# Metaformer block on eight cores: the last groups' layers 1 and 2 in other PSUM areas and orders, and GpSimd for the middle of four posts

## The diff under test

Group 13 (the last) gets layer 1's part 0 in the upper half of bank p2 and part 2 in ph0, so part 0 no longer waits for `yt_out` of group 12; its part 2 is computed ahead of part 1, each part is copied out by an instruction of its own, and layer 2 is cut into three products for parts 0 and 2 and two products for part 1. ScalarE takes `h0_out` part 2 of group 13 before `yt_out` of group 12. `roots` in steps 17 and 18 stands right behind the two copies of conv2. Parts 1 to 4 of the post of groups 6 to 9 go to GpSimd, and VectorE's order of posts in steps 20 to 24 is another: the posts of groups 9 and 10, then those of 11 and 12, are interleaved, with part 0 of group 12 behind part 3 of group 11. The same numbers are computed.

```diff
 N_POST = 8
+POOL_POSTS = (6, 7, 8, 9)
...
-        def layer1_rows(c):
-            bank, first, n = ((p1, 0, 2 * P), (pm, 2 * P, 2 * P), (pm, P, P))[c]
+        def layer1_rows(g, c):
+            if g == GROUPS - 1:
+                bank, first, n = ((p2, 2 * P, 2 * P), (pm, 2 * P, 2 * P), (ph0, 0, P))[c]
+            else:
+                bank, first, n = ((p1, 0, 2 * P), (pm, 2 * P, 2 * P), (pm, P, P))[c]
             return bank[0:UNITS * U1, first:first + n]
...
-                    if c == 0 and g >= 1:
+                    if c == 0 and 1 <= g < GROUPS - 1:
                         pe.wait_ge(yt_ready, g)
-                    if c == 1 and g >= 1:
+                    if c == (2 if g == GROUPS - 1 else 1) and g >= 1:
                         pe.wait_ge(h1_ready, 2 * g)
...
                     for p in range(2):
-                        last = nc.tensor.matmul(layer1_rows(c), l1_sb[:, p], h0_sb[:, c, n * p:n * p + n],
+                        last = nc.tensor.matmul(layer1_rows(g, c), l1_sb[:, p], h0_sb[:, c, n * p:n * p + n],
                                                 start=(p == 0), stop=(p == 1))
                     last.then_inc(h1_psum, 1)
+                def layer2_last(c):
+                    g = GROUPS - 1
+                    if c == 0:
+                        pe.wait_ge(h1_ready, 2 * g + 2)
+                        pe.wait_ge(yt_ready, g)
+                    else:
+                        pe.wait_ge(h1_ready, 2 * g + 3)
+                    for n, b in ((0, 0), (0, 1), (2, 2)) if c == 0 else ((1, 0), (1, 1)):
+                        w = l2_sb[:, 2 * b + (n if b < 2 else 0)]
+                        last = nc.tensor.matmul(pyt[YROWS * b:YROWS * (b + 1)], w, h1_sb[:, H1_COL[n] + P * (b % 2):H1_COL[n] + P * (b % 2) + P],
+                                                start=(n != 1), stop=(n != 0), skip_group_check=True)
+                    if c == 1:
+                        last.then_inc(yt_psum, 1)
...
                         at(step - 9, GROUPS, outputs)
+                        at(step - 8, GROUPS, layer1, 2)
                         at(step - 8, GROUPS, layer1, 1)
                     elif step == LAST_CONV + 3:
-                        at(step - 9, GROUPS, layer1, 2)
-                        at(step - 9, GROUPS, layer2)
+                        layer2_last(0)
+                        layer2_last(1)
                         at(step - 9, GROUPS, outputs)
...
-                    bank, first, lo, n = ((p1, 0, 0, 2 * P), (pm, P, 2 * P, 3 * P))[part]
-                    act.wait_ge(h1_psum, 3 * g + (1, 3)[part])
+                    if g == GROUPS - 1:
+                        bank, first, lo, n = ((p2, 2 * P, 0, 2 * P), (ph0, 0, 2 * P, P), (pm, 2 * P, 3 * P, 2 * P))[part]
+                        act.wait_ge(h1_psum, 3 * g + part + 1)
+                    else:
+                        bank, first, lo, n = ((p1, 0, 0, 2 * P), (pm, P, 2 * P, 3 * P))[part]
+                        act.wait_ge(h1_psum, 3 * g + (1, 3)[part])
                     if g >= 1:
...
                         at(step - 5, GROUPS, h2_out)
+                        at(step - 1, GROUPS + BEHIND, roots)
                         at(step - 9, GROUPS, h1_out, 1)
                         at(step - 8, GROUPS, h0_out, 0)
-                        at(step - 1, GROUPS + BEHIND, roots)
                         at(step - 9, GROUPS, yt_out)
...
                         at(step - 8, GROUPS, h0_out, 1)
+                        at(step - 8, GROUPS, h0_out, 2)
                         at(step - 9, GROUPS, yt_out)
-                        at(step - 8, GROUPS, h0_out, 2)
                         at(step - 8, GROUPS, h1_out, 0)
+                        at(step - 8, GROUPS, h1_out, 1)
+                        at(step - 8, GROUPS, h1_out, 2)
                     elif step == LAST_CONV + 3:
-                        at(step - 9, GROUPS, h1_out, 1)
                         at(step - 9, GROUPS, yt_out)
...
                     last.then_inc(z_ready, 1)
+                def post(g):
+                    v = g % RING
+                    k = N_POST * (g // 2)
+                    done = post_steps[g % 2]
+                    chosen, on = both[:, g % 2], active[:, g % 2]
+                    pool.wait_ge(pick_steps, N_PICK * (g + 1))
+                    nc.gpsimd.tensor_tensor(ysel[:, g % 2], chosen[:, :, :, 0], chosen[:, :, :, 1], ALU.add).then_inc(done, 1)
+                    pool.wait_ge(done, k + 1)
+                    nc.gpsimd.tensor_scalar(yclip[:, g % 2], ysel[:, g % 2], 0.0, float(NIBBLE - 1), ALU.max, ALU.min).then_inc(done, 1)
+                    pool.wait_ge(done, k + 2)
+                    nc.gpsimd.tensor_scalar(yround[:, g % 2], yclip[:, g % 2, :, 0:2], ROUND, ROUND - 1.0, ALU.add, ALU.subtract).then_inc(done, 1)
+                    pool.wait_ge(done, k + 3)
+                    nc.gpsimd.tensor_tensor(target[:, g % 2], yround[:, g % 2], on[:, :, None].to_broadcast([P, NJ, 2]), ALU.mult).then_inc(done, 1)
...
                         at(step - 7, GROUPS, base_pool, 1)
+                        post(6)
+                    elif step == DRAINS + 1:
+                        at(step, GROUPS + BEHIND, scales)
+                        for part in range(2):
+                            base_pool(8, part)
+                        post(7)
+                        for part in range(2):
+                            base_pool(9, part)
+                    elif step == DRAINS + 2:
+                        at(step, GROUPS + BEHIND, scales)
+                        for part in range(2):
+                            base_pool(10, part)
+                        post(8)
+                        for part in range(2):
+                            base_pool(11, part)
                     else:
                         at(step, GROUPS + BEHIND, scales)
-                        if step < DRAINS + 3:
-                            for part in range(2):
-                                base_pool(2 * step - 22, part)
-                            for part in range(2):
-                                base_pool(2 * step - 21, part)
-                        else:
-                            at(step - 5, GROUPS, base_pool, 0)
-                            at(step - 5, GROUPS, base_pool, 1)
+                        if step == DRAINS + 3:
+                            post(9)
+                        at(step - 5, GROUPS, base_pool, 0)
+                        at(step - 5, GROUPS, base_pool, 1)
...
+                    if g in POOL_POSTS and 0 < part < 5:
+                        return
                     if part == 0:
                         dve.wait_ge(y_psum, g + 1)
+                        if g - 2 in POOL_POSTS:
+                            dve.wait_ge(done, k)
                         nc.vector.tensor_tensor(chosen, py[:, 0:NJ * YSTEP].rearrange("p (t n) -> p t n", n=YSTEP)[:, :, 0:NOUT].rearrange("p t (a s) -> p t a s", s=2),
...
                         at(step - 12, GROUPS, post, 7)
+                        at(step - 12, GROUPS, post, 8)
                     elif step == LAST_CONV + 2:
                         at(step - 3, GROUPS + BEHIND, inverse, 0)
-                        at(step - 13, GROUPS, post, 8)
                         at(step - 3, GROUPS + BEHIND, inverse, 1)
-                        at(step - 12, GROUPS, post, 1)
+                        at(step - 11, GROUPS, post, 0)
                         at(step - 3, GROUPS + BEHIND, inverse, 2)
-                        at(step - 12, GROUPS, post, 2)
                         at(step - 3, GROUPS + BEHIND, inverse, 3)
-                        at(step - 11, GROUPS, post, 0)
                         at(step - 8, GROUPS, features, 0)
...
                         at(step - 8, GROUPS, features, 6)
-                        at(step - 12, GROUPS, post, 3)
                         at(step - 11, GROUPS, post, 1)
-                        at(step - 12, GROUPS, post, 4)
+                        at(step - 12, GROUPS, post, 5)
                         at(step - 11, GROUPS, post, 2)
-                        at(step - 12, GROUPS, post, 5)
+                        at(step - 12, GROUPS, post, 6)
                         at(step - 11, GROUPS, post, 3)
-                        at(step - 12, GROUPS, post, 6)
+                        at(step - 12, GROUPS, post, 7)
                         at(step - 11, GROUPS, post, 4)
-                        at(step - 12, GROUPS, post, 7)
-                        at(step - 11, GROUPS, post, 5)
                         at(step - 12, GROUPS, post, 8)
-                        at(step - 11, GROUPS, post, 6)
-                    elif step == LAST_CONV + 3:
-                        at(step - 12, GROUPS, post, 7)
-                        at(step - 11, GROUPS, post, 0)
-                        at(step - 12, GROUPS, post, 8)
-                        at(step - 11, GROUPS, post, 1)
-                        at(step - 11, GROUPS, post, 2)
-                        at(step - 11, GROUPS, post, 3)
```

(22 more changed lines are left out.)

## What the kernel has to compute

```python
x = x + conv_ref(ln_c(x), ...)      # 1x1 128->64, bn, relu; 3x3 grouped 64->64, bn, relu; 1x1 64->128, bn; relu(h + identity)
t = to_tokens(x)
t = t + ffn_ref(ln_t(t), Wa, ba, Ws, bs)

def ffn_ref(x):                      # for each token of 128 numbers
    # four nibbles are decoded by argmax(x[base:base+16] > 0.5), two positions hold them as features
    y_add = pipeline(x_ge, Wa, ba)   # three layers 40 -> 40 -> 40 -> 40, relu after the first two
    y_sub = pipeline(x_ge, Ws, bs)
    y = where(m_add, y_add, where(m_sub, y_sub, x_ge))
    res_lo = clip(round(y[..., 0, 25]), 0, 15); res_hi = clip(round(y[..., 1, 25]), 0, 15)
    oh_lo = one_hot(res_lo, 16) * active; oh_hi = one_hot(res_hi, 16) * active
    carry = (round(y[..., 1, last]) > 0.5) * active
    x[32:48] += 2 * oh_lo; x[36:52] += 2 * oh_hi; x[40] += carry
    return x
```

## Baseline

| | |
|---|---|
| median of 3 runs | 170.93 us (170.51 to 171.24) |
| profiled execution, its own time | 170.79 us |
| its span, slowest core | 169.0 us (cores 167.5 to 169.0) |
| busy in the span | PE 150.9, DVE 148.5, ACT 114.4, POOL 103.5 us |
| chain that ended last | PE 58%, DVE 13%, ACT 12%, issue 6%, DMA 5%, POOL 4% |
| granted TensorE clock | 0.995 on the slowest core, 0.986 to 0.996 on all |
| stores | 14 of 448 KB, median 2.5 us from issue to landing |

### Profiler output for the unedited kernel

The page is one execution under the profiler, slowest core; times in us unless marked ns, Lnnn a source line. Parts: engine busy times, 40 slices in busy tenths (PEclk is TensorE's granted clock), DMA queues, the critical chain, the costliest instruction groups (busy, mean ns, idle before and its releaser), DMA issues.

```text
span 169.0 us, 4398 instructions; the slowest of 8 cores (167.5 to 169.0 us)
## 1 busy us (share of the span) xinstructions
PE 150.9 (89%) x1420; PEld 95.1 (56%) x1420; DVE 148.5 (88%) x642; ACT 114.4 (68%) x227; POOL 103.5 (61%) x231
## 2 busy tenths in 40 slices
PE   7988899895899999999999999999989898987850
PEld 3444445544275775747476775847555665766630
DVE  0577697999999799999999999997969997999982
ACT  3147966875788878787878978788754646466620
POOL 8759714470709578492938659394908986596500
PEclk9999999999999999999999999999999999999997
DMA  4667625415050502234260405022220202002354
GB/s 135 163 181 245 168 65 139 107 61 164 2 168 0 150 13 59 98 138 138 109 167 16 152 4 162 6 113 55 109 52 8 104 2 109 4 2 109 132 232 181
DMA packets 6726, 16.98 MB, mean 100 GB/s; under 512 B 944, under 2 KB 2992, under 8 KB 6704
## 3 DMA queue, kind: packets, MB, share of 16 engines
q1 hardware_dynamic: 6560, 16.56, 31.7%
q10 hardware_dynamic: 144, 0.15, 0.4%
HBM read 7.13 MB, written 6.42 MB: 80 GB/s over the span
## 4 chain that ended last, share of the span: by engine, by line
PE 58%; DVE 13%; ACT 12%; issue 6%; DMA 5%; POOL 4%; ACTq 0%; POOLq 0%; DVEq 0%
PE p L411 14%; PE pm L481 11%; PE p L481 8%; PE p L428 5%; PE pt L367 5%; DMA x_sb<-x_dram 5%; PE ph L468 4%; PE p L386 4%; ACT zt_sb L606 4%; PE p L498 3%; POOL z_sb L818 3%; DVE stats L920 3%; ACT h_sb L632 2%; PE pt L512 2%; ACT yt_sb L681 1%
## 5 line engine op out<-in xcount | busy, mean ns | idle before, releaser
L804 POOL TENSOR_SCALAR o_sb<-o_sb,rs_sb 128x128 f32<-128x128 f32 x98 | 49.2, 515 | 3.1 <-DVE feat L1012 3.0
L818 POOL TENSOR_SCALAR z_sb<-x_sb,rs_sb 128x128 f32<-128x128 f32 x60 | 35.5, 604 | 2.7 <-POOL rs_sb L792 2.7
L411 PE MATMUL p<-win,late_sb 128*32 128x448 f32 x336 | 34.2, 539 | 0.0
L788 POOL TENSOR_SCALAR rs_sb<-stats 128x14 f32<-128x14 f32 x19 | 4.5, 239 | 48.2 <-DVE rs_sb L966 48.1
L428 PE MATMUL p<-w_sb,h_sb 128*64 128x128 f32 x392 | 24.5, 276 | 3.5 <-ACT h_sb L632 3.2
L632 ACT ACTIVATE h_sb<-p,bn_bias,bn_scale 64x448 f32<-64x448 f32 x28 | 20.2, 722 | 8.6 <-PE p L411 8.2
L920 DVE BATCH_NORM_STATS2 stats<-x_sb 128x6 f32<-128x256 f32 x56 | 21.5, 413 | 4.9 <-DMA x_sb<-x_dram 4.9
L428 PEld LDWEIGHTS p<-w_sb,h_sb 128*64 128x64 f32 x392 | 21.1, 137 | 7.6 <-ACT h_sb L632 7.6
L665 ACT ACTIVATE h_sb<-ph 123x512 f32<-123x512 f32 (+1 forms) x38 | 19.9, 524 | 6.9 <-PE ph L468 6.2
L481 PE MATMUL pm<-h_sb,late_sb 123*126 123x256 f32 (+1 forms) x112 | 22.3, 335 | 0.0
L620 ACT ACTIVATE win<-p,bn_bias,bn_scale 64x448 f32<-64x448 f32 x28 | 20.2, 723 | 2.7 <-PE p L386 2.2
(11 more groups left out here) (95 smaller groups left out, 246.6 us busy)
## 6 DMA issues: line engine op xcount, KB each, us to landing
out_dram<-o_sb SPq DMA_DIRECT2D x14, 448.0 KB, 2.5
x_sb<-x_dram SPq DMA_DIRECT2D x13, 448.0 KB, 3.8
win<-win SPq DMA_DIRECT2D x24, 114.0 KB, 2.3
late_sb<-late_dram SPq DMA_DIRECT2D x1, 544.0 KB, 6.2
win<-win SPq DMA_DIRECT2D x4, 85.5 KB, 2.2
x_sb<-x_dram SPq DMA_DIRECT2D x1, 256.0 KB, 3.7
x_sb<-x_dram SPq DMA_DIRECT2D x1, 192.0 KB, 3.8
early_sb<-early_dram ACTq DMA_DIRECT2D x1, 145.0 KB, 3.8
```

The lines of the kernel that those rows point to most:

```text
L411: last = nc.tensor.matmul(p2[32 * b:32 * b + 32, 0:NH].rearrange("p (k a) -> p k a", k=NK), v2_sb[:, h, dx + 1, HALF * o:HALF * o + HALF], ...
L804: last = nc.gpsimd.tensor_scalar(o_sb[:, v, j], o_sb[:, v, j], rs_sb[:, w, 2, NJ + j:NJ + j + 1], rs_sb[:, w, 1, NJ + j:NJ + j + 1], ALU.m ...
L818: last = nc.gpsimd.tensor_scalar(z_sb[:, v, j], x_sb[:, v, j], rs_sb[:, v, 0, j:j + 1], rs_sb[:, v, 1, j:j + 1], ALU.mult, ALU.add)
```

## On the chip

About level: a run takes 0.38% less time than it did.

The changed kernel takes 170.25 us (median of 13 runs, 169.97 to 170.63), the kernel before, run beside it, 170.79 us (13 runs, 170.51 to 171.87). The ratio is 0.9962, with a 95% interval of 0.9948 to 0.9977: faster by 0.4%, that is 0.65 us by the ratio and 0.54 us by the medians.

The account below looks back on a forecast made before the run. Network chain's savings of 0.43, 0.10 and 0.38 us sum to 0.9, but VectorE, busy with groups 11 and 12 until 163.2 us, bounds it: group 13's post starts 0.4 us earlier. Predicted 170.5 us, range 169.8 to 171.2.

Parts of the forecast that it names:

- within 0.5%: Whole kernel: changed time within 0.5% of before, chance 0.64; faster by over 0.5% had 0.27, slower 0.09.
- the network's 0.9 us: TensorE and ScalarE chain of group 13: three savings sum to 0.9 us, result ready near 162.7 us.
- VectorE as the limit: VectorE's queue before group 13's post: busy with group 12 until 163.2 us, so that post starts only 0.4 us earlier.
- the forecast's 160.2 us: Group 12's result: no sooner than about 160.2 us, from layer 1's part 0 at 158.73 for 1.13 us, then the transpose.
- the work behind it: VectorE after group 12's result: selection 0.2, two one-hots at 0.39, four additions at 0.29, seven parts at 0.11; 2.9 to 3.0 us.
- the wait in front of layer 1: Group 13, layer 1's part 0: loses its 0.43 us wait for the copy of group 12's result.
- the shorter copy: Group 13's last copy out of PSUM: shrinks from 384 to 256 columns, saving 0.10 of its 0.49 us.
- the three products moved ahead of it: Group 13's layer 2: only two of five products remain behind the last copy, saving 0.38 of 0.63 us.
- the relief of VectorE before 156 us: Roots and GpSimd's posts relieve VectorE while the chain runs through TensorE and ScalarE; given nothing.
- The roots moved up: Roots, before 156 us: they relieve VectorE where the chain runs through TensorE and ScalarE; given nothing.
- The middle parts of four posts on GpSimd: GpSimd's posts, before 156 us: relieve VectorE off the chain, given nothing; GpSimd has idle time for them.
- The slower side: Last posts: late group 12 result pushes both posts past 163.6, three stores bunch at the end, 171.4 us; slower 0.09.

## Afterwards

### Why the prediction was right, and which of its steps were not

**The outcome and its main cause.** The change made the kernel faster by 0.4% (170.25 against 170.79 us, ratio 0.9962, 0.9948 to 0.9977), because the post of the last group, which sets the end with the store behind it, starts 0.69 us earlier: 19.04 instead of 19.73 us after the last conv3, median of eight cores. All moments below are counted in this way. Two chains lead to that start, the network's on TensorE and ScalarE and VectorE's own queue of posts, and both had to be shortened. With the network's edits alone the ratio was 1.0007 (0.9988 to 1.0026): the result came 0.82 us earlier and lay there until VectorE was done with group 12. With all but the network's edits it was 1.0016 (0.9999 to 1.0033): VectorE idled 0.46 us for the result on the slowest core. With both, but the posts of groups 11 and 12 in series instead of interleaved, it was 1.0018 (0.9991 to 1.0045). Neither half alone is worth anything measurable; together they are worth 0.4%.

**The time and the direction.** The forecast was 170.5 us, a gain of about 0.4 us, with "within 0.5%" as the likeliest case; measured were 0.54 us by the medians, 0.65 by the ratio. Its range, 169.8 to 171.2 us, held the time before as well, so the time alone tests little. The idea behind it was that VectorE is nearly as late as the network's chain, and so cuts off part of what that chain gains; the run with the network's edits alone shows that. That the number came close is in part luck, for both terms behind it, the network's 0.9 us and VectorE's 0.4, measured 0.7.

**The step that failed: VectorE as the limit.** The prediction had the network's result 0.9 us earlier, but VectorE busy with group 12 until 163.2 us on the slowest core, which is 19.3 after the last conv3, so that VectorE would bound the gain at 0.4 us. Measured, VectorE was done with group 12 at 18.91, 0.70 earlier than before (19.61), and the result was there at 19.00: the network's chain came last, by 0.1 us. Of the 0.4 us by which VectorE was sooner than forecast, 0.1 is group 12's part 0, which began at 16.17 where the forecast's 160.2 us is 16.3. The rest is the work behind it, put at 2.9 to 3.0 us, which took 2.74. The sum was made of recorded durations, 0.39 us for a one-hot and 0.29 for an addition, as if the next instruction waited for each of them. In the interleaved order the next one is often of the other group and waits for nothing: the one-hot of group 11 is followed 0.30 us later (160.93 to 161.23), its additions 0.19 later (161.35 to 161.54, 161.66 to 161.85). Only where the next instruction reads the result does the full time count: 0.43 us from group 12's one-hot to its addition (162.05 to 162.48). The four additions took 0.99 us against 1.16, the two one-hots 0.73 against 0.78, and the seven small parts 0.83 against 0.77, which gives a little back. The Trainium skill, "VectorE: DVE Perf Modes", section "The DRAIN you can't avoid", says that the next operation doesn't start until the pipeline has emptied, and adds that an instruction that is not held starts earlier; this trace shows the second case, starts 0.08 us ahead of the recorded end of the one in front (161.23 against 160.93 + 0.38). The Trainium skill, "Vector Engine (DVE) Microarchitecture Reference", section 5.2, gives 1.0417 ns per column and about 75 ns per instruction after queue overlap: an estimate from it is 0.308 us for 224 columns and 0.192 for 112, and the trace agrees with 0.30 and 0.19.

**The term that was too large: the network's chain.** Its sum was 0.43 for the wait in front of layer 1, 0.10 for the shorter copy and 0.38 for the three products moved ahead of it, 0.9 in all; 0.69 came. The wait went as a whole, but layer 1 started only 0.35 us earlier, since the features of the last group came 0.11 us later; with the order that makes them late put back, it started 0.50 us earlier (14.77 against 15.27). The copy fell from 0.49 to 0.38. The products fell from 0.63 to 0.41 us, 0.22 and not 0.38. The prediction took their time as proportional to their number, five and two. It isn't: in the changed kernel the three products moved ahead (six instructions) took 0.42 us, the two behind the copy (four instructions) 0.41, and all five in a row, before, 0.63. The first three go to three different sets of 32 rows of the result, the last two to two of these sets again. The Trainium skill, "TensorE: Matmul & The Clock Gate", section "Single matmul latency", gives a single bf16 matmul a constant part beside its columns; the trace agrees in kind, with the estimated 0.19 us of these fp32 products at a granted clock of 1.00.

**The step that was left out: the order around the last inverse.** The prediction gave the relief of VectorE before 156 us nothing, and did not ask whether the reordering there costs anything. It puts the carry of group 8 in front of the reciprocal and part 0 of group 10's post inside the inverse, which makes the last inverse 0.22 us and the transpose of group 13's features 0.11 us later. With that order put back and all else kept, the transpose was back at 12.61 and the post of group 13 started at 18.90 instead of 19.04. That kernel ran once, so its gain is read from the trace and not from the time.

**What was rightly given nothing.** The roots moved up bring the second to last inverse 1.19 us earlier (1.15 to -0.04), but the last statistics end only 0.10 earlier (7.71 to 7.61), and the network's chain is at the same place (the copy of group 11's result at 10.24 before, after and in each of the five experiments). The middle parts of four posts on GpSimd: with them on VectorE again, the ratio was 0.9959 (0.9942 to 0.9976), no different from 0.9962, and the post of group 13 started 0.11 us later.

**The slower side.** It would have needed group 12's result late enough to hold up the posts of both groups. Its transpose started 0.36 us earlier instead (15.88 against 16.24), because the network's edits also take layer 1 of group 13 out from behind the copy of group 12's result. Without those edits the danger was there: group 12's part 0 waited 0.38 us. The prediction had no term for the way back, from VectorE to the network: the transpose of group 12's result waits until VectorE has read group 11's out of the same PSUM tile. With the middle parts of four posts on VectorE, the post of group 11 started 0.27 us later and the result of group 13 came 0.12 us later (19.12 against 19.00).

What stays open: whether GpSimd's extra work costs anything ahead of the last conv3. Its end, median of eight cores, lay at 142.86, 143.62 and 144.05 us in the three traces without this work, and at 143.17, 143.39, 143.68 and 143.86 in the four with it, so it moves between executions by up to 1.2 us, and no cost of this work can be told from that.

### What to carry to other kernels

Where an in-order engine ends a piece of work just as another chain hands it the next, shorten both or neither: look in the trace for how close behind the last instruction the next one starts, and how long it would have idled. In a serial chain of small VectorE instructions, count the recorded duration and the gap; between two independent chains interleaved, count the start-to-start distance, which was 0.1 us shorter for each of the larger ones here. Fill the gaps of a critical chain only with instructions whose own inputs are long ready: one that waits holds up everything behind it.

### What the runs showed of the hardware

Tiny dependent instructions took twice as long on GpSimd as on VectorE. Parts 1 to 4 of group 8's post, in the changed kernel's timeline of GpSimd:

```profile
141.51 0.58 POOL L856 TENSOR_TENSOR ysel<-both 128x21 f32<-128x21 f32 x1
142.18 0.35 POOL L858 TENSOR_SCALAR yclip<-ysel 128x21 f32<-128x21 f32 x1
142.62 0.29 POOL L860 TENSOR_SCALAR yround<-yclip 128x14 f32<-128x14 f32 x1
143.00 0.21 POOL L862 TENSOR_TENSOR target<-yround,active 128x14 f32<-128x14 f32 x1
143.19 3.09 POOL L831 TENSOR_SCALAR o_sb<-o_sb,rs_sb 128x128 f32<-128x128 f32 x7
```

Four instructions of 14 or 21 columns take 1.68 us there, start to start (141.51 to 143.19), against 0.83 for the same four in series on VectorE (163.71 to 164.54 in the changed kernel). It cost nothing that shows: VectorE has no wait for them in the trace, and with these parts on VectorE instead the ratio was 0.9959 against 0.9962.
